# A graph kernel's last iteration: edge columns by matmul, residual on TensorE, a one-pass spread of the attention weights and 22 matmuls without use

**Profiler page.** The page is one execution under the profiler, slowest core; times in us unless marked ns, Lnnn a source line. Parts: engine busy times, 40 slices in busy tenths (PEclk is TensorE's granted clock), DMA queues, the critical chain, the costliest instruction groups (busy, mean ns, idle before and its releaser), DMA issues.

```text
span 525.0 us, 7579 instructions
## 1 busy us (share of the span) xinstructions
PE 461.2 (88%) x2512; PEld 396.9 (76%) x2512; DVE 374.7 (71%) x957; ACT 358.1 (68%) x729; POOL 92.0 (18%) x110
## 2 busy tenths in 40 slices
PE   8969999999999999998999978999879989822561
PEld 7747877899988888897977857998757889822350
DVE  3485685667876878689869766798577788971536
ACT  3352599878668988568779874777898866850403
POOL 3150241000025100004230000023330001322003
PEclk9999999999999999999999997999989988975767
DMA  7510004010012000002431000004320000433002
GB/s 245 193 44 22 21 20 120 4 38 11 13 60 78 24 2 1 0 2 65 117 103 39 2 0 1 0 23 121 100 81 1 1 0 2 122 103 96 0 1 80
DMA packets 31642, 25.67 MB, mean 49 GB/s; under 512 B 2530, under 2 KB 27492, under 8 KB 31348
## 3 DMA queue, kind: packets, MB, share of 16 engines
q1 hardware_dynamic: 30132, 21.00, 12.7%
q0 software_dynamic: 1472, 4.20, 2.8%
HBM read 16.80 MB, written 8.39 MB: 48 GB/s over the span
## 4 chain that ended last, share of the span: by engine, by line
PE 64%; DVE 15%; ACT 9%; issue 4%; DMA 4%; POOL 3%; POOLq 0%; SPq 0%; DVEq 0%; ACTq 0%
PE ps L938 12%; PE ps L939 11%; PE ps L940 11%; PE ps L983 6%; PE ps L987 6%; PE ps L984 6%; ACT gates L550 4%; PE ps L1077 2%; DVE stats L807 2%; PE ps L1117 2%; DMA x_in<-x 1%; PE ps L1110 1%; PE ps L1125 1%; DVE res L930 1%; PE ps L1096 1%
## 5 line engine op out<-in xcount | busy, mean ns | idle before, releaser
L550 ACT ACTIVATE gates<-ps,lbias 128x256 f32<-128x256 f32 (+3 forms) x312 | 160.5, 569 | 34.2 <-PE ps L987 33.2
L514 POOL TENSOR_TENSOR rstd<-rstd,half_c 128x4 f32<-128x4 f32 x32 | 34.1, 1066 | 297.3 <-DVE rstd L813 297.3
L938 PE MATMUL ps<-h_t,wl_s 128*128 128x256 f32 (+3 forms) x240 | 81.4, 339 | 2.4 <-DVE h_t L864 1.5
L940 PE MATMUL ps<-h_t,wl_s 128*128 128x256 f32 (+3 forms) x240 | 79.7, 332 | 0.0
L939 PE MATMUL ps<-h_t,wl_s 128*128 128x256 f32 (+3 forms) x240 | 79.5, 331 | 0.0
L983 PE MATMUL ps<-rec,wl_s 128*128 128x256 f32 (+3 forms) x192 | 59.8, 317 | 4.0 <-ACT rec L640 3.1
L558 ACT ACTIVATE res<-res,shift,rstd 128x128 f32<-128x128 f32 x120 | 49.4, 484 | 16.2 <-POOL shift L519 15.9
L984 PE MATMUL ps<-rec,wl_s 128*128 128x256 f32 (+3 forms) x192 | 59.3, 315 | 0.0
L628 ACT ACTIVATE gates<-cell 128x512 f32<-128x512 f32 (+2 forms) x88 | 45.2, 525 | 16.7 <-DVE cell L762 14.6
L987 PE MATMUL ps<-rec,wl_s 128*128 128x256 f32 (+3 forms) x192 | 53.4, 319 | 3.1 <-DVE rec L800 3.1
L938 PEld LDWEIGHTS ps<-h_t,wl_s 128*128 128x128 f32 x240 | 45.7, 190 | 9.0 <-DVE h_t L864 2.1
(11 more groups left out here) (155 smaller groups left out, 1028.7 us busy)
## 6 DMA issues: line engine op xcount, KB each, us to landing
x_in<-x SPq DMA_DIRECT2D x16, 256.0 KB, 3.8
...
```

The source lines that it names most:

```text
L514: pool.tensor_tensor(r, r, half_c[:, 0:1].broadcast_to([128, G]), ALU.pow).then_inc(S[done], 1)
L550: act.activation(gates[:, s, g, 0:w], gate_bank(p, t, k, i, g)[:, 0:w], ACT.Tanh if g == GG else ACT.Sigmoid, bias=lbias[:, 0, p - 1, g:g ...
L938: mm(o, l[HI], r[HI], start=start, stop=False)
L940: return mm(o, l[LO], r[HI], start=False, stop=stop)
```

**Old kernel.**

- median of 3: 523.9 us
- profiled execution, span: 526.83 us, 525.0 us
- TensorE matmul busy: 461.2 us (88%)
- VectorE busy: 374.7 us (71%)
- ScalarE busy: 358.1 us (68%)
- GpSimd busy: 92.0 us (18%)
- chain that ended last: TensorE 64%, VectorE 15%, ScalarE 9%, issue 4%, DMA 4%, GpSimd 3%
- mean granted TensorE clock: 0.945

**Reference program.**

```python
def layer0(x, adj):                        # graph convolution, then four LSTMs
    h = relu(adj @ (x @ Wg0 + bg0))
    h = relu(adj @ (h @ Wg1 + bg1))
    for p in 1, 2, 3, 4:                   # LSTM over windows of p tokens
        last = lstm_last(W[p], windows of p tokens of h)
        h[:, last token of each window] = last
    return h

def layer1(H, W_lin, W_val, a, W_out, A0, src, dst):
    Xq, Xv = heads(H @ W_lin.T), heads(H @ W_val.T)
    e = sum(leaky_relu(Xq[:, src] + Xq[:, dst]) * a) + log(A0[src, dst] + EPS)
    attn = softmax of e over the edges with the same src
    Y = segment_sum(attn * Xv[:, dst], src)
    return Y @ W_out.T

x = layernorm(x + layer0(x, adj))
x = layernorm(x + layer1(x, ..., adj, src, dst))
```

**Change tried.** All in the last iteration unless said otherwise. PUT, G and GS are dropped: `SG` makes, for each chunk of tokens, a 0/1/2 matrix `pick` (128 tokens x 512 columns: source plus destination, and destination) on VectorE; `XH` and `XL` split the normalised chunk in a high and a low part; `GM` (chunks 0 to 2) and `GX` (chunk 3) multiply them into four PSUM banks, which then hold what the transposes gave. The residual of the second layer is added by TensorE (identity times the split chunk, in O's bank), and statistics and normalisation read PSUM. In every iteration the attention weights are split in a high and a low fp32r part on 48 partitions, so AB is one fp32r matmul for each batch where it was an fp32 one. 22 matmuls whose result is not used run before the last iteration's first AB. The lists of jobs of all engines are written anew, also for the earlier iterations, and one more pair of matmuls sorts the destinations at the start.

```diff
+            def pick_edges(c, b, i):
+                for hl in (HI, LO):
+                    ins = mm(bank(("GM", "0", i), b), x1_s[:, hl, c, b * D:(b + 1) * D], pick[:, c, :],
+                             start=(c == 0 and hl == HI), stop=(c == 3 and hl == LO))
+                return ins
...
+                elif kind == "GM":
+                    c = int(at)
+                    pe.wait_ge(S["picked"], N["picked"][at, i])
+                    pe.wait_ge(S["x1_high"], N["x1_high"][at, i])
+                    pe.wait_ge(S["x1_low"], N["x1_low"][at, i])
+                    for b in range(G):
+                        pick_edges(c, b, i)
+                elif kind == "GX" and i == last:
+                    b = int(at)
+                    pe.wait_ge(S["picked"], N["picked"]["3", i])
+                    pe.wait_ge(S["x1_rest"], b // 2 + 1)
+                    pick_edges(3, b, i).then_inc(S["gx_full"], 1)
...
                 elif kind == "AB":
                     k = int(at)
+                    if i == ITERS - 1 and k == WARM_AT:
+                        for _ in range(WARM_LAST):
+                            mm(bank(job), adj_s[:, HI, 0, 0:128], adj_s[:, HI, 0, :], start=True, stop=True)
                     pe.wait_ge(S["attn_ready"], i + 1)
                     for b in range(2):
-                        m = mm(bank(job)[:, b * E:(b + 1) * E], eall[:, 2 * k + b, :], sm[:, 0, :],
+                        m = mm(bank(job)[:, b * E:(b + 1) * E], eall[:, 2 * k + b, :], attn[:, :],
                                start=True, stop=True)
...
                 elif kind == "O":
                     c = int(at)
+                    if i == last:
+                        for hl in (HI, LO):
+                            mm(bank(job), ident_r[:, :], x1_s[:, hl, c, :], start=(hl == HI), stop=False)
                     pe.wait_ge(S["mw_ready"], 2 * i + 2)
...
+                elif kind == "SG":
+                    c = int(at)
+                    dve.wait_ge(S["z_full"], max(N["z_full"][str(b), i] for b in (2, 3)))
...
+                    link(TS(pick[:, c, E:2 * E], ends[:, 1, :], node[:, c:c + 1], None, ALU.is_equal))
+                    dve.scalar_tensor_tensor(pick[:, c, 0:E], ends[:, 0, :], node[:, c:c + 1],
+                                             pick[:, c, E:2 * E].bitcast(f32), ALU.is_equal, ALU.add)\
+                        .then_inc(S["picked"], 1)
...
+                elif kind == "XL":
+                    c = int(at)
+                    pool.wait_ge(S["x1_high"], N["x1_high"][at, i])
+                    pool.tensor_tensor(x1_s[:, LO, c, :].rearrange("p (b d) -> p b d", b=G), res[:, :, c, :],
+                                       per_batch(x1_s[:, HI, c, :]).bitcast(f32), ALU.subtract)\
+                        .then_inc(S["x1_low"], 1)
...
-                    TT(s0, s0, s2, ALU.mult).then_inc(S["attn_ready"], 1)
+                    link(TT(s0, s0, s2, ALU.mult))
...
+                    link(dve.tensor_copy(attn[0:16, :], s0))
+                    TT(attn[32:48, :], s0, attn[0:16, :].bitcast(f32), ALU.subtract).then_inc(S["attn_ready"], 1)
...
             def statistics(n, k, sem, done, i):
...
+                of = out_sum(k, i) if n else res[:, :, k, :]
                 for b in range(G):
-                    ins = dve.bn_stats(stats[:, b, k, :], res[:, b, k, :])
+                    ins = dve.bn_stats(stats[:, b, k, :], of[:, b, :])
```

More of the change, by code:

```diff
@@ L21 @@
 GATE_OF = {"i": GI, "g": GG, "f": GF, "o": GO}
-C_ID, C_MASK, C_NROW, C_IOTA, C_EDGE, C_ONES, C_EALL, C_END = (
-    0, 128, 192, 704, 960, 962, 1090, 1602)
+C_ID, C_MASK, C_NROW, C_IOTA, C_EDGE, C_ONES, C_EALL, C_NODE, C_END = (
+    0, 128, 192, 704, 960, 962, 1090, 1602, 1606)
 CHAINS = [(1, 0), (1, 1), (1, 2), (1, 3), (2, 0), (2, 1), (3, 1), (3, 0), (4, 0), (4, 1)]
@@ L82 @@
[L82 to L95, removed]
+    U0@0 U1@1 W@23 Z0@4 Z1@5 U2@6 Y0@7 Y1@0 U3@1 Z2@2 Z3@3 1: U0@4 0: P@5 Y3@6 H1@1 Y2@3 H0@0 H3@2 H2@7 E@51
+    L102@643 L100@027 L101@643 L103@027 1: U1@1 Z0@5 0: L200@643 L201@027 1: Z1@5 Y0@4 0: LN@1 1: U2@6 0: L210@3205
@@ new lines @@
+    L211@1742 1: Y1@6 Z2@0 U3@3 Y2@5 0: L301@714 L300@206 1: Z3@3 2: U0@1 0: L311@5470 L310@2631 1: Y3@5 0:
+    L321@4702 L320@6315 N0@4 L401@702 2: Z0@3 0: L400@165 2: U2@0 0: N1@7 N2@4 L411@2651 L410@7406 2: U1@2 0:
+    L421@5147 2: Z1@0 0: L420@3612 2: U3@5 0: L431@4073 L430@6125 1: H1@0 H0@4 H2@7 H3@3 2: Y0@1 0: N3@6 2: Z2@2 1:
+    L100@504 L101@736 L103@520 L102@471 L200@362 2: Y1@7 3: U0@4 2: Z3@3 Y2@5 3: U1@0 1: L201@176 L210@3425 0: GX0@1
+    GX3@0 GX1@6 1: L211@7342 L301@510 3: Z0@6 0: GX2@7 2: Y3@3 0: Q0@4 3: Z1@2 0: V0@1 Q1@5 1: L300@067 L311@1243 0:
@@ new lines @@
+    SC@0 1: L310@7562 3: U3@1 1: L321@4350 3: U2@7 0: AB0@6 AB1@2 V1@4 1: L320@3501 L400@674 0: MW1@2 1: L401@530 0:
+    MW0@1 1: L410@6472 0: O1@0 O2@3 1: L411@5146 0: O0@7 O3@2 1: L420@0351 L421@4672 L430@3051 N2@6 L431@4725 2:
+    H2@0 H3@3 1: N0@1 2: H1@6 1: N1@7 2: H0@4 3: Y1@2 Y0@5 2: L100@013 3: Z2@7 2: L101@641 L103@036 1: N3@2 3: Z3@4
+    2: L102@130 L200@261 L201@306 L210@1203 3: Y3@5 2: L211@4672 L301@103 3: Y2@5 1: GX0@6 GX2@4 GX1@7 GX3@2 2:
+    L300@103 L311@6415 1: Q0@0 Q1@3 2: L310@2674 1: SC@1 V1@5 2: L321@0362 L320@7451 1: V0@2 AB0@0 AB1@7 2: L400@345
@@ new lines @@
+    1: MW0@6 MW1@1 2: L401@207 L410@3456 1: O2@0 O1@7 2: L411@1234 L420@5607 1: O3@2 2: L421@1346 1: O0@0 2:
+    L430@5273 N1@1 L431@4602 N2@5 3: H0@7 H2@3 2: N3@1 3: H3@6 2: N0@4 3: H1@0 L100@527 L102@134 L101@605 L103@271
+    L200@340 L201@526 2: GX3@1 GX2@7 GX0@3 GX1@4 3: L210@5026 L211@1453 L301@072 2: Q0@6 Q1@4 V1@1 V0@5 3: L300@370
+    L311@2416 2: SC@7 3: L310@0354 L321@2160 2: AB1@7 AB0@3 3: L320@5162 L400@043 L401@715 2: MW0@6 MW1@2 3:
+    L410@4017 2: O0@3 O2@5 O1@2 3: L411@4601 L420@7324 2: O3@6 3: L421@0175 N0@2 L430@6431 N1@0 L431@7526 N2@4 N3@3
@@ L96 @@
+    GM0@1057 GM1 GM2 GX2 GX1 GX0 GX3 Q0@2 Q1@6 V1@4 V0@3 SC@5 AB1@0 AB0@1 MW1@7 MW0@2 O1@4 O0@6 O2@3 O3@5
 """
 ACT_ORDER = """
[L98 to L111, removed]
@@ L127 @@
-    2: F0 F3 3: TC420 i431 g431 f431 o431 TC431 A1 g430 i430 f430 o430 TC430 A2 A0 GX3 GX1 GX2 GX0 Q1 Q0 V0 V1 SC
-    MW0 MW1 F2 F0 F1
+    CA0 CA1 CA2 CA3 X0 X1 W U0 X2 U1 X3 Z0 Z1 LW 1: X0 0: Y1 U2 Y0 U3 1: X1 0: Z3 Z2 1: U0 X2 0: H1 Y3 Y2 H0 H3 H2
+    i102 g102 o102 i100 g100 o100 i101 g101 TC102 TC100 TC101 o101 i103 g103 R100 o103 R101 R102 1: U1 0: TC103 1:
+    X3 Z0 0: g200 i200 R103 o200 TC200 g201 i201 R200 1: Z1 0: TC201 LN 2: X0 1: Y0 0: o201 1: U2 0: g210 R201 f210
+    i210 o210 TC210 g211 i211 R210 f211 o211 TC211 1: Y1 Z2 0: R211 2: X1 1: U3 Y2 0: g301 o301 i301 g300 i300 TC301
@@ new lines @@
+    o300 TC300 R301 1: Z3 0: R300 2: U0 X2 0: i311 g311 f311 o311 TC311 i310 g310 f310 R311 o310 TC310 1: Y3 0: R310
+    i321 g321 f321 o321 TC321 g320 R321 f320 i320 o320 g401 i401 o401 TC320 TC401 g400 o400 i400 R320 TC400 A0 2: U2
+    3: X0 0: g411 i411 f411 o411 g410 i410 f410 2: Z0 0: TC411 A1 TC410 o410 2: X3 U1 0: g421 i421 f421 A2 TC421 2:
+    Z1 0: o421 i420 g420 f420 o420 TC420 2: U3 3: X1 0: g431 i431 f431 o431 TC431 g430 i430 f430 o430 TC430 1: H1 H0
+    H2 H3 2: Y0 1: i100 2: Z2 1: g100 o100 i101 TC100 g101 o101 R100 g103 TC101 0: A3 1: R101 g102 i102 i200 i103
@@ new lines @@
+    TC102 o103 TC103 2: Y1 1: o102 R103 3: X2 1: R102 3: U0 1: g200 2: Z3 1: o200 TC200 2: Y2 3: X3 1: R200 3: U1 1:
+    i201 o201 g201 TC201 i210 g210 f210 R201 o210 0: GX0 1: TC210 0: GX3 GX1 1: R210 i211 g211 f211 o211 TC211 g301
+    i301 o301 0: GX2 3: Z0 1: TC301 R211 0: Q0 2: Y3 1: R301 0: V0 3: Z1 0: Q1 1: i300 o300 g300 TC300 g311 i311
+    R300 f311 o311 TC311 g310 i310 f310 R311 0: SC 1: TC310 3: U3 1: o310 i321 g321 f321 o321 3: U2 1: TC321 R310 0:
+    V1 1: R321 g320 i320 f320 o320 i400 TC320 o400 g400 0: MW1 1: R320 TC400 o401 g401 0: MW0 1: i401 TC401 g410
@@ new lines @@
+    i410 f410 o410 TC410 i411 g411 f411 o411 TC411 0: F2 1: g420 i420 f420 o420 TC420 g421 i421 f421 o421 0: F3 1:
+    TC421 0: F0 1: f430 g430 i430 o430 0: F1 1: g431 TC430 i431 f431 o431 TC431 A2 2: H2 H3 H1 1: A0 2: H0 1: A1 2:
+    g100 i100 3: Y1 2: o100 i101 g101 TC100 o101 TC101 g103 R100 i103 o103 R101 i102 g102 o102 TC103 TC102 g200 o200
+    i200 R102 R103 TC200 3: Y0 1: A3 2: g201 i201 R200 3: Z3 2: TC201 o201 3: Z2 2: g210 R201 i210 f210 o210 TC210
+    3: Y3 2: R210 g211 i211 f211 o211 TC211 i301 g301 o301 R211 TC301 1: GX0 GX2 GX3 2: R301 3: Y2 2: i300 g300 o300
@@ new lines @@
+    1: GX1 2: i311 TC300 g311 f311 R300 o311 1: Q0 2: TC311 1: Q1 2: R311 g310 i310 f310 o310 TC310 R310 1: V1 SC 2:
+    o321 i321 i320 g321 g320 f320 f321 o320 1: V0 2: TC321 TC320 R321 R320 i400 g400 o400 1: MW0 2: TC400 1: MW1 2:
+    g401 o401 i401 TC401 i410 g410 f410 o410 TC410 g411 i411 f411 o411 TC411 g420 1: F1 2: f420 i420 o420 1: F2 2:
+    TC420 g421 i421 f421 o421 TC421 1: F3 2: g430 i430 f430 o430 TC430 1: F0 2: g431 i431 f431 o431 A1 TC431 3: H0
```

(156 more changed lines are left out.)

55 lines of the change are left out of this document (9 added, 46 removed).

**After the run.** Run time went down by 2.9%.

The changed kernel took 508.62 us (median of 4 runs, 508.0 to 509.23) against 523.78 us before; the ratio is 0.9705, 95% interval 0.9679 to 0.9731. That is 15.2 us less. The profiled execution took 508.0 us with a span of 506.2 us.

What follows compares the result with a forecast made beforehand. TensorE was taken to bound most of the span, but the last iteration's tail to be a chain of waits. The tail's -15.5 us and -2 us from earlier iterations gave 506.5 us, range 501 to 512.

Steps and rivals of the forecast that it cites:

- The main cause: Last iteration, after the last normalisation: without store, gather and transposes, selection matmuls end at 476 to 479; 9 us gained.
- Q and V at full clock: Last iteration's tail: with TensorE no longer idling 17 us, these matmuls run at 0.23 us, not 0.43; 2 us less.
- Softmax: Last iteration's tail: two extra small VectorE operations, 0.42 us each, add 0.9 us.
- The one-pass spread: Last iteration's tail: 3.76 us of fp32 matmuls become four of 0.2 us; VectorE's multiplies set the pace; 2.9 us less.
- The 22 matmuls keep the clock up for what follows: During the last softmax: about 5 us of idle matmuls at full clock fit inside its 6.4 us and keep the clock up.
- The residual on TensorE: Output of the last iteration: four additions of 0.6 us each leave VectorE's serial chain; 2.5 us less.
- The lists of jobs and the cheaper spread in the earlier iterations: Earlier iterations: spread frees perhaps 1.4 us of TensorE each, against 0.9 on VectorE; with new job order, -2 us in all.
- The other side: Reordered jobs stall TensorE 4 to 5 us per overlapped iteration, 22 matmuls run at half clock: about 527 us; slower 0.02.
- the sum for the tail: Last iteration's tail, edge columns, Q and V, softmax, spread and output together: -9 - 2 + 0.9 - 2.9 - 2.5 = -15.5 us.

**Why the prediction was right, and where a step failed.**

**The main cause** of the 15.2 us is that the last iteration no longer stores its normalised rows to DRAM, gathers them back and transposes them. With only this undone the kernel took 521.2 us in place of 508.6; with only this (and the new lists) kept, 514.4 us against 522.6 us without it. From the last `rstd` of the first norm to the first Q matmul it is 17.26 us in the trace before and 6.69 us after. The prediction put this at 9 us, by a sum of what remains behind that `rstd` (GpSimd's split of a chunk and sixteen selection matmuls at 0.43 or 0.23 us each), and it was 10.6. The cause was right. The size was off by the clock: the sum left it open and put the end 6 to 9 us after the `rstd`, but the clock was 1.00 from 465 us on, after 2.7 us of the first selection matmuls, and the last sixteen took 3.95 us together, 0.25 us each. They ended 5.4 us after the `rstd`.

**Q and V at full clock, 2 us forecast.** 1.46 us came: 5.12 us to the softmax against 6.58. Part of it varies in the kernel with the round trip: with the new lists alone it took 5.28 us, with the round trip alone put back 6.68, by the moment at which the clock came back. All five profiled kernels with selection matmuls had 5.12 or 5.13 us there. The granted clock was 0.50 into Q in the trace before, where TensorE had been busy 0.10 us of the 17 in front of the transposes, and 1.00 in the changed kernel, where it had been busy 4.98 of the 6.7 us in front of Q; these are the two levels of 1.2 and 2.4 GHz. The Trainium skill, "TensorE: Matmul & The Clock Gate", section "What's actually happening", says that the throttled state is the default and activity releases it; the traces agree.

**Softmax, 0.9 us more forecast for the two small operations that split the weights.** 0.68 us: the rounding copy takes 0.29 us and not 0.42, the subtraction 0.43.

**The one-pass spread, 2.9 us less forecast.** 2.64 us came, but the prediction credited the cheaper form with what the clock gives as well. Four traces hold all four combinations of this stretch:

| spread, us | at half clock | at full clock |
|---|---|---|
| fp32 | 4.62 | 2.86 |
| one pass, split | 2.23 | 1.97 |

So of the 2.64 us some 1.75 are the clock (fp32 at half against full) and 0.9 the cheaper form. At full clock that 0.9 us stands against 0.7 us that the split costs in the softmax, so next to nothing is left. With the fp32 spread alone put back the kernel took 508.3 us, no more than the changed one; but there the clock also came back earlier in O, which gave 1.5 us, and the part in front of the last `rstd` was 1.4 us longer. At half clock the cheaper form is worth 2.4 us. Whether it saves anything in the earlier iterations is not shown.

**The MW stretch, for which nothing was forecast**, became 0.73 us shorter (4.24 against 4.97), with its first 1.2 us at a granted clock of 0.95.

**The 22 matmuls keep the clock up for what follows.** This step failed. The 22 idle matmuls fit into the softmax as forecast (5.3 us), but end 2 us before the spread. The clock fell at 488.8 us, inside MW, and stayed at 0.50 until 495.4, through the first half of O. Without them it was at 0.50 from 482.9 to 493.0, through spread and MW, and up again for O. So the 22 matmuls moved the half clock to a later stage and gained nothing: 508.7 us without them, 508.6 us with them. With 31 in their place, up to the spread itself, the clock stayed at 1.00 and the kernel took 506.7 us.

**The residual on TensorE, 2.5 us less forecast.** 0.88 us came. The mechanism was right: where O ran at full clock the stretch from the first O matmul to the last but one `rstd` took 5.86 to 5.89 us in four kernels, against 8.29 us before and 7.94 us with VectorE's additions in the new lists, 2.1 to 2.4 us less. In the changed kernel O began at half clock, so the first two chunks' matmuls took 4.2 us on the chain and VectorE waited for them. The price of the extra identity matmuls, 0.43 us each at half clock, had not been counted. This is the failed step on the clock once more. No run put back the residual alone; its worth is read from this stretch.

**The lists of jobs and the cheaper spread in the earlier iterations, 2 us less forecast.** Not shown. The lists alone give a ratio of 0.9964 (0.9926 to 1.0001); the tail's stretches add up to 15.5 us, which leaves nothing of the measured 15.2 for the front. Whether the lists gain 1 to 2 us stays open.

**The other side** (stalls of the reordered jobs, the idle matmuls at half clock beyond the softmax) did not occur: the lists alone took 522.6 us, no longer than the kernel before, and the 22 matmuls ran at 1.00.

That the sum for the tail, -15.5 us, is what the tail gave between the two profiles, -15.5 us, is luck. It counted 1.6 us too little gain for the edge columns, 0.7 for MW and 0.2 for the softmax, and against it 1.6 us too much for O, 0.5 for Q and V and 0.3 for the spread. The 2.1 us between the forecast of 506.5 us and the 508.6 are the 2 us in front of the tail that don't show.
